# A graph layer's edge attributes: transposing the stack by DMA instead of on TensorE

## The diff under test

Each half's stack is padded to 128 columns and transposed as a whole by one DMA transpose (SBUF to SBUF, bf16), which SP issues when the stack is finished; layer 1 reads the transposed tiles where the DMA has put them. TensorE's 16 transposes and ScalarE's four copies of a half are gone, with the bank `ps_t`, which becomes a third `ps_g`. `attr_hi` now waits for the DMA that read the stack two halves earlier.

```diff
+BANKS = 3
+KP = P
 def peg_bank(k, j):
-    return (j + k * PEG[0]) % 2
+    return (j + k * PEG[0]) % BANKS
...
-        stack = [sb(f"stack{k}", [P, HTILES, KS], bf16) for k in range(2)]
+        stack = [sb(f"stack{k}", [P, HTILES, KP], bf16) for k in range(2)]
+        stackT = [sb(f"stackT{k}", [KP, HTILES, TILE], bf16) for k in range(2)]
-        stackT = [sb(f"stackT{k}", [KS, BLOCK * TILE], bf16) for k in range(2)]
-        ps_t = bank("ps_t", bf16)
-        ps_g = [bank(f"ps_g{k}") for k in range(2)]
+        ps_g = [bank(f"ps_g{k}") for k in range(BANKS)]
...
+            def transpose(u, k):
+                h = 2 * u + k
+                sp.wait_ge(stack_done, h + 1)
+                sp.nop(nofuse=True)
+                wait_count(sp, l1_done, HALF * (h - 1))
+                sp.nop(nofuse=True)
+                sp.dma_start_transpose(stackT[k][:, :, :], stack[k][:, :, :].rearrange("p t f -> p (t f)")
+                                       ).then_inc(stackT_in[k], 16)
...
+            transpose(0, 0)
+            load_half(1, 0)
+            transpose(0, 1)
+            load_half(1, 1)
+            transpose(1, 0)
-            with sp.Fori(1, UNITS) as u:
+            with sp.Fori(2, UNITS) as u:
                 load_half(u, 0)
+                transpose(u - 1, 1)
                 load_half(u, 1)
+                transpose(u, 0)
             load_half(UNITS, 0)
+            transpose(UNITS - 1, 1)
+            transpose(UNITS, 0)
...
             def attr_hi(u, k):
                 act.wait_ge(nat_in[k], 16 * u + 16)
-                wait_count(act, t_done, HALF * (2 * u + k - 1))
+                wait_count(act, stackT_in[k], 16 * u)
...
-            def copy_stack(u, s):
-                b = UNIT * u + s
-                act.wait_ge(t_done, b + 1)
-                wait_count(act, l1_done, b - 1)
-                a.copy(stackT[s % 2][:, :], ps_t[0:KS, 0:BLOCK * TILE]).then_inc(copy_done, 1)
...
-            def transpose(u, s):
-                b = UNIT * u + s
-                if s % HALF == 0:
-                    pe.wait_ge(stack_done, 2 * u + s // HALF + 1)
-                wait_count(pe, copy_done, b)
-                for j in range(BLOCK):
-                    last = nc.tensor.transpose(ps_t[0:KS, j * TILE:(j + 1) * TILE],
-                                               stack[s // HALF][:, (s % HALF) * BLOCK + j, :], ident_b[:, :])
-                last.then_inc(t_done, 1)
...
             def layer1(u, s):
                 b = UNIT * u + s
-                pe.wait_ge(copy_done, b + 1)
+                k, q = s // HALF, s % HALF
+                if q == 0:
+                    pe.wait_ge(stackT_in[k], 16 * u + 16)
                 wait_count(pe, relu_done, b - 1)
-                mm(ps_l1[s % 2][0:D, :], w1_s[:, :], stackT[s % 2][:, :], start=True, stop=True).then_inc(l1_done, 1)
+                mm(ps_l1[s % 2][0:D, :], w1_s[:, :],
+                   stackT[k][0:KS, q * BLOCK:(q + 1) * BLOCK, :].rearrange("k t e -> k (t e)"),
+                   start=True, stop=True).then_inc(l1_done, 1)
```

More of the change, by code:

```diff
@@ L134, in gnn_layer @@
         ident = sb("ident", [P, P])
-        ident_b = sb("ident_b", [P, P], bf16)
         ones = sb("ones", [P, P])
@@ L182, in gnn_layer @@
         nat_in = [sem(f"nat_in{k}") for k in range(2)]
+        stackT_in = [sem(f"stackT_in{k}") for k in range(2)]
         srcx_done, pick_done, ahi_done, ar_done, amid_done, stack_done = (
@@ L186, in gnn_layer @@
         gathered = [sem(f"gathered_in{s}") for s in range(UNIT)]
-        t_done, copy_done, l1_done, relu_done, l2_done, msg_done = (
-            sem(n) for n in ("t_done", "copy_done", "l1_done", "relu_done", "l2_done", "msg_done"))
+        l1_done, relu_done, l2_done, msg_done = (
+            sem(n) for n in ("l1_done", "relu_done", "l2_done", "msg_done"))
         hot_done, scat_done, agg_done = (sem(n) for n in ("hot_done", "scat_done", "agg_done"))
@@ L226, in gnn_layer @@
         assert NODE_TASKS <= 2 * HALF
-        ps_count = ps_g[1 - peg_bank(1, 0)][0:1, 0:1]
+        ps_count = ps_g[peg_bank(1, 2)][0:1, 0:1]
         ps_out = [ps_g[0], ps_g[1], ps_l1[0], ps_l1[1], ps_l2[0]]
@@ L398, in turn @@
                 k, q = s // HALF, s % HALF
-                if not last or s + 1 < REST:
-                    copy_stack(*((u, s + 1) if s + 1 < UNIT else (u + 1, 0)))
                 early = known(u) and u == 0 and s < HALF
@@ L413, in _ @@
             attr_mid(0, 0)
-            copy_stack(0, 0)
             for s in range(UNIT):
@@ L451, in _ @@
             pe.wait_ge(const_rows, 4)
-            pe.wait_ge(idents, 2)
+            pe.wait_ge(idents, 1)
             pe.wait_ge(w_in, 96)
@@ L524, in turn @@
             def turn(u, s, last=False):
-                if not last or s + 1 < REST:
-                    transpose(*((u, s + 1) if s + 1 < UNIT else (u + 1, 0)))
                 early = known(u) and u == 0 and s < HALF
@@ L542, in turn @@
                     node_task(2 * s + 1)
-            transpose(0, 0)
             for s in range(UNIT):
@@ L624, in _ @@
                 v.memset(r_sb[k][D:D + 1, :], 1.0).then_inc(const_rows, 1)
-                v.memset(stack[k][:, :, KA:KS], 1.0).then_inc(const_rows, 1)
+                v.memset(stack[k][:, :, KA:KP], 1.0).then_inc(const_rows, 1)
             for q, (c0, c1) in enumerate(CHUNKS):
@@ L656, in _ @@
             v.tensor_scalar(ident[:, :], diff[:, :], 0.0, None, ALU.is_equal).then_inc(idents, 1)
-            v.tensor_scalar(ident_b[:, :], diff[:, :], 0.0, None, ALU.is_equal).then_inc(idents, 1)
             v.tensor_copy(first[:, :], first_i[:, :]).then_inc(srcx_done, 1)
```

## The computation

```python
h = maximum(layernorm(x), 0)
w = relu(edge_attr @ W1.T + b1) @ W2.T + b2     # (E, 96)
msg = w * h[src]                                # gather of rows
agg = segment_sum(msg, dst, num_segments=N)     # scatter-add
out = x + relu(h @ Ws.T + bs + agg @ Wn.T + bn)
```

## Where the time went without the edit

| | |
|---|---|
| time, median of 3 runs | 888.73 us (887.37 to 888.96) |
| the profiled execution's own time | 886.7 us |
| its span in the profile | 884.8 us |
| TensorE matmul busy | 838.6 us (95%) |
| GpSimd busy | 645.7 us (73%) |
| VectorE busy | 558.1 us (63%) |
| ScalarE busy | 315.3 us (36%) |
| share of 16 DMA engines: GpSimd's queue, SP's queue | 18.8%, 7.8% |
| TensorE's granted clock, 50 to 850 us | 1.00 of full speed |

### Its profile

One profiled execution on the slowest core, in us unless ns is written; L12 is line 12 of the kernel. 1 busy time (PEld: TensorE's weight loads), 2 busy tenths in 40 slices (PEclk: granted clock), 3 DMA queues, 4 the chain that ended last, 5 costly groups with the idle time before them and its releaser, 6 DMA issues.

```text
span 884.8 us, 24916 instructions
## 1 busy us (share of the span) xinstructions
PE 838.6 (95%) x8048; PEld 754.7 (85%) x8048; DVE 558.1 (63%) x2235; ACT 315.3 (36%) x530; POOL 645.7 (73%) x674
## 2 busy tenths in 40 slices
PE   0589999999999999999999999999999999999997
PEld 0478888889889898889889889888888888888897
DVE  6666666666666666566666666665666666666651
ACT  3624333333343333333334333333343343333330
POOL 4877777777777777777777777777777777777750
PEclk9889999999999999999999999999999999999997
DMA  5223232232222232232232222222322222322211
GB/s 158 48 54 72 53 67 58 55 69 55 54 70 55 54 71 53 55 69 55 54 70 53 55 69 55 60 64 53 67 58 53 68 56 53 71 53 55 55 33 55
DMA packets 44689, 53.90 MB, mean 61 GB/s; under 512 B 19851, under 2 KB 33254, under 8 KB 44676
## 3 DMA queue, kind: packets, MB, share of 16 engines
q0 software_dynamic: 21088, 32.43, 18.8%
q1 hardware_dynamic: 23588, 21.31, 7.8%
HBM read 51.29 MB, written 2.40 MB: 61 GB/s over the span
## 4 chain that ended last, share of the span: by engine, by line
PE 91%; POOL 3%; issue 2%; DVE 1%; DMA 1%; SPq 0%; DVEq 0%; ACT 0%; POOLq 0%
PE ps_g L519 52%; PE ps_l L492 17%; PE ps_ag L504 10%; PE ps_t L477 5%; PE ps_l L485 5%; POOL gathered L306 3%; PE ps_l L606 1%; DMA x_sb<-x_in 1%; PE ps_g L606 1%; DVE pick L707 1%; DMA h_rows<-h_sb 0%; PE ps_l L468 0%; POOL tmp_n L316 0%; PE ps_g L468 0%; POOL h_sb L320 0%
## 5 line engine op out<-in xcount | busy, mean ns | idle before, releaser
L306 POOL DMA_INDIRECT gathered<-h_rows,idx x659 | 637.3, 967 | 205.2 <-issue 194.4
L519 PE MATMUL ps_g<-h_part,pick 125*128 125x288 bf16 x3675 | 681.6, 286 | 8.0 <-DVE gathered L726 1.8
L519 PEld LDWEIGHTS ps_g<-h_part,pick 125*128 125x128 bf16 x3675 | 353.8, 115 | 42.8 <-DVE gathered L726 18.8
L718 DVE TENSOR_TENSOR msg<-ps_l,gathered 128x384 f32<-128x384 f32 x202 | 112.7, 558 | 293.3 <-PE ps_l L492 288.3
L492 PE MATMUL ps_l<-w_sb,relu 97*128 97x96 f32 x1616 | 287.7, 261 | 0.0
L492 PEld LDWEIGHTS ps_l<-w_sb,relu 97*128 97x128 f32 x1616 | 266.1, 191 | 21.7
L381 ACT COPY stackT<-ps_t 122x512 bf16<-122x512 bf16 x202 | 118.3, 586 | 438.8 <-PE ps_t L477 435.8
L707 DVE TENSOR_SCALAR pick<-srcx 125x384 bf16<-125x384 f16 x1250 | 261.2, 277 | 0.4
L504 PEld LDWEIGHTS ps_ag<-hot,msg 128*96 128x96 f32 x1616 | 228.9, 163 | 20.4 <-issue 0.5
L504 PE MATMUL ps_ag<-hot,msg 128*96 128x32 f32 x1616 | 223.1, 220 | 0.5 <-DVE aggT L746 0.5
L387 ACT ACTIVATE relu<-ps_l 96x512 f32<-96x512 f32 x202 | 120.6, 597 | 3.1 <-PE ps_l L485 3.1
(11 more groups left out here) (73 smaller groups left out, 121.6 us busy)
## 6 DMA issues: line engine op xcount, KB each, us to landing
gathered<-h_rows,idx POOLq DMA_INDIRECT x659, 2.5
srcb<-src_rows SPq DMA_DIRECT2D x50, 187.5 KB
nat<-attr_half SPq DMA_DIRECT2D x51, 136.0 KB
out_rows<-h_sb SPq DMA_DIRECT2D x5, 234.4 KB
idx<-src_half SPq DMA_DIRECT2D x51, 8.0 KB
x_sb<-x_in SPq DMA_DIRECT2D x2, 336.0 KB
h_rows<-h_sb SPq DMA_DIRECT2D x2, 336.0 KB
dst_sb<-dst_tiles SPq DMA_DIRECT2D x1, 408.0 KB, 5.2
```

Source lines behind the costliest of these rows:

```text
L306: pool.indirect_dma_start(g_sb[k][:, j, :], None, h_dram[:, :], bass.IndirectOffsetOnAxis(ap=idx_sb[k][:, j:j + 1], axis=0)).then_inc(gath ...
L519: last = mm(ps[:, 0:NPARTS * D], pick[k][:, c, at * TILE:(at + 1) * TILE], h_part[:, c].rearrange("p n f -> p (n f)"), start=(c == 0), sto ...
L718: v.tensor_tensor(msg[s % 2][:, :, :], ps_l2[s % 2][:, 0:BLOCK * D].rearrange("p (j f) -> p j f", j=BLOCK), g_sb[k][:, q * BLOCK:(q + 1) * ...
```

## On the chip

Slower: a run takes 1.2% more time than it did.

The changed kernel takes 898.68 us (median of 4 runs, 896.83 to 899.72) against 888.05 us for the kernel before on the same chip: 1.22% slower, ratio 1.0122 with a 95% interval of 1.0094 to 1.0151. The profiled execution has a span of 897.1 us against 884.8.

What follows compares the result with a forecast made beforehand. The prediction took the loop through the DMA transpose to bound the kernel: 11.1 us plus 6.5 us landing makes 17.6 us a half, 1.1 us more than now, times 50 halves 55 us: about 940 us, range 881 to 1,120.

Steps and rivals of the forecast that it cites:

- TensorE's saved time would give back only 0.1 us a half: Steady stage: GpSimd's gathers, 16.4 us a half, stay, so removing TensorE's transposes gives back some 0.1 us of 16.53.
- A gain of the size forecast, 3 to 5 us: Whole run: what removing TensorE's transposes can give back in all, since GpSimd's gathers stay.
- A half takes about 11.1 us plus the landing time: Loop from VectorE's finished stack through the DMA to layer 1: 15.6 − 4.5 + T = 11.1 + T a half.
- The landing time of 6.5 us: DMA transpose of the 512 KB stack: 6.5 us by size from a 408 KB load in 5.2 us, more if slower.
- everything above 5.3 us: DMA landing time in the steady loop: up to T = 5.3 us it hides behind the gathers.
- the 55 us: Steady halves: at 6.5 us of landing a half takes 17.6 us, 1.1 us more than now, times 50 halves.

## Looking back

### Why the size was five times too large, and the direction right for another reason

**Main cause of the measured outcome.** The change made the kernel 10.6 us slower because SP, which works in order, issues the second half's transpose behind a load of gather indices that waits for gathers: it goes out at 46.4 us, 9 us after its stack is written, and TensorE waits 8.1 us. Of the 12.3 us between the two profiles 9.2 us are there when the sixth half's stack is written. The steady halves (a half is 16 tiles of 128 edges) took 16.47 us against 16.46 and cost nothing, but nor could they win the delay back, since the loop through the DMA takes about as long as a half's gathers. With only the loads of indices moved behind the transposes, the ratio to before falls from 1.0122 to 1.0043 (1.0009 to 1.0078), 889.02 us. With the order left alone and each transpose cut in two DMAs, so that the first eight tiles land earlier, the kernel makes the late start good in four halves and takes 886.55 us, ratio 0.9985. With the cut and the second transpose moved forward it takes 881.89 us, 0.8% faster than before. So the loss takes both, the late issue and a loop without slack: by the ratios, mending the order takes back about two thirds of it, and slack all that can be measured.

**TensorE's saved time would give back only 0.1 us a half: held.** GpSimd issued 578 gathers between 120 and 850 us before, 1.26 us each, and 574 after, none with a wait over the usual 0.3 us; 13 make 16.4 to 16.5 us, a half. With 49 of the 51 transposes left out altogether a half still took 16.54 us and the kernel 892.8 us (887.7 to 898.2), though TensorE was free of the transposes' work, 45 us by its busy time. A gain of the size forecast, 3 to 5 us, and a little more (7 us) appeared only where the work kept close to the gathers, with the cut transposes and the earlier issue.

**A half takes about 11.1 us plus the landing time: the loop is there, the sum is only rough.** At the measured 5.4 us it gives 16.5 us, and 16.47 were measured. That match proves little by itself, since 13 gathers take as long, and since layer 1 started 5.6 us (median) after the stack's last write and not 5.4, so that the rest of the loop took 10.9 us. That the loop set TensorE's pace is shown by the chain that ended last, 30% of it landings of DMAs and 2% GpSimd, and by the halves of 15.4 to 15.9 us that followed the late start once the transposes were cut in two. Transposing each stack twice made a half 21.4 us and the kernel 1,142 us (one run); there the sum is 2 us short, of which the granted clock of 0.90 may account for 1.2 us (an estimate, if all of the 10.9 us go by the clock).

**The landing time of 6.5 us, scaled by size from a load of 408 KB in 5.2 us: this is the step that failed.** The 512 KB landed in 5.4 us, 1.1 us sooner. That is little, but in the prediction's sum everything above 5.3 us is paid in each of 50 halves, 5 us in the run for every tenth, and below it the DMA hides behind the gathers. With 5.4 us in place of 6.5 the same sum gives 16.5 us a half, as long as before. So the 55 us that the prediction put there came to about 0.6 us (741.2 − 740.6 in 45 halves).

**What was left out: the start and SP's queue.** The prediction took a transpose to be issued as soon as its stack is written. In the steady stage after the change that is so: SP waited for the stack ahead of 50 of the 51 transposes. At the one that remains it waited for gathers, and that one set the result. That the kernel came out slower, as forecast, is thus in good part luck: on the way that the forecast took, longer steady halves, almost nothing was lost. The diff showed the other way: `transpose(0, 1)` stands behind `load_half(1, 0)`, whose last lines wait for gathers.

**What stays open.** With the order mended the kernel is still 0.4% slower than before by the ratio (0.1% by the medians); eight of its runs lie at 887.2 to 890.7 us and two at 898.5 and 899.3. The gathers' mean duration changed from kernel to kernel between 964 and 975 ns, 7 us in 659 gathers. The transposes' traffic is not the likely reason: with 49 of them left out it was 975 ns, and with the cut ones 964. From 120 to 850 us the kernel after has 85 gathers of over 1.0 us, and 81 of them overlap VectorE's write of `hot`, the 0/1 matrix of the scatter; before, there are 48, and 31 overlap it. So the longer gathers go together with these writes; whether the writes lengthen them was not tried. Nor was the third bank taken back alone; TensorE's weight loads for the picks stood idle 42.8 us before and 14.8 after, but what that is worth in time is not shown.

### What to carry to other kernels

Before crediting work taken from a busy engine, look for another engine without gaps: here GpSimd, 73% busy, issued without a pause and set the half, and its busy share hid that. When work moves to a DMA, write down what stands in front of it in the issuing engine's order, at the start too, and what that waits for; then compare the closed loop through the landing time with the pace of the rest, for a loop with no slack keeps every delay that it once receives, and here landing the first part earlier gave it slack.

### What the runs showed of the hardware that was not expected

**The DMA transpose.** A transpose of 128 x 2,048 bf16 values from SBUF to SBUF takes SP's queue 1.9 to 3.0 us to issue and lands 4.9 to 5.6 us after the start of its issue, 97 GB/s by the median (524,288 bytes in 5.4 us). It goes in small packets: SP's queue has 129,668 packets after and 23,588 before, about 2,080 for each transpose, some 250 bytes each. Cut in two, each issue took 1.3 us. The Trainium skill, "Advanced Engine Details and Errata", section "X-Bar Transpose (TRN2)", expects 350 to 400 GB/s; by that figure 512 KB would be an estimate of 1.3 to 1.5 us of transfer. The trace does not agree: the landing time as a whole, 5.4 us, is far longer, though no run here separates transfer from fixed time.

**TensorE's clock at the end.** In the last stage the granted clock falls from 1.00 (2.4 GHz) to 0.50 (1.2 GHz) and stays there, and when it falls differs between kernels. Stretches of 4 us (busy us with instruction counts of PE, PEld, DVE, ACT, POOL; granted clock; DMA share; GB/s), before:

```profile
864.80:868.80 4.00, 3.68 (x32) 3.71 (x32) 0.36 (x2) 0.00 (x0) 0.00 (x0) 1.00 0.02 6
868.80:872.80 4.00, 4.00 (x19) 4.00 (x18) 0.66 (x1) 0.00 (x0) 0.00 (x0) 0.85 0.06 18
```

The same view with only the second transpose moved forward (median 896.45 us; this profile is of its slowest run, 900.31):

```profile
858.40:862.40 4.00, 2.51 (x26) 2.12 (x24) 2.42 (x11) 0.59 (x1) 2.34 (x3) 1.00 0.67 97
862.40:866.40 4.00, 4.00 (x26) 4.00 (x26) 0.94 (x3) 0.00 (x0) 0.00 (x0) 0.59 0.01 2
```

In the second the clock falls right after a stretch in which TensorE stood 1.5 us in front of the last transposed stack, some 30 us ahead of its last product. The 20 products behind it that make the nodes' own rows took 4.37 us, against 2.40 before the change, and from the last gather to the end that profile has 38.0 us against 27.7. In the kernel after TensorE stood as long, at 865.5 us, and the clock fell only at about 877 us, so the wait alone does not say when it falls. An earlier fall goes some way to explain why the runs of such kernels differ by 7 to 12 us: with 49 transposes left out, the five runs at 895.1 to 898.2 us had a mean granted clock of 0.975 to 0.976 and the five at 887.7 to 890.5 us one of 0.982 to 0.990. No run isolates it.
